# A four-layer graph network on 1,354 nodes: step 2's mask product on GpSimd, its kept sums as a column of ones, step 1's sums in halves

### What does this kernel compute?

```python
def _adj_from_feats(Xa, W1, W2, W3):
    logits = (Xa @ W1) @ W2 @ (Xa @ W3).T / TAU          # 1354 x 1354
    idx = jnp.argsort(-logits, axis=1)
    csum = jnp.cumsum(softmax(take_along_axis(logits, idx, 1)), axis=1)
    k_i = jnp.sum(csum < 0.9, axis=1) + 1
    keep = ...                                           # the k_i largest, earlier columns first among equals
    return softmax(where(keep, logits, -inf), axis=1)

for s in range(2):
    A = _adj_from_feats(Xa, W1, W2, W3)
    Xf, Xb, Xa = Rf @ Xf, Rb @ Xb, A @ Xa                # Xf, Xb: row- and column-normed adjacency
    Z = Z + (Xf @ U1[s] + Xb @ U2[s] + Xa @ U3[s])
Y = layernorm(X + Z) * gamma + beta                      # layer 4 then takes relu(layernorm(x + Y))
```

### What was edited?

In step 1 the turned weights and the rows are held as a high half (rounded to fp32r) and a low half (the rest). ScalarE's copy writes the high half of the weights, VectorE subtracts it from PSUM to give the low half, GpSimd splits the rows earlier, and each float32 matmul becomes three of type fp32r. In step 2 the mask product of the first ten tiles goes to GpSimd, the last stays on VectorE; the scan's constant of one is read from PSUM in float32 and no longer from SBUF in bf16; the kept sum is column 257 of the product, from a column of ones beside the rows; a tile's output is added three tiles later and not two, and layer 4's input parts move by one tile.

```diff
 # GpSimd
+            pool.wait_ge(xa_made, NT)
+            for t in range(NT):
+                r = rows(t)
+                pool.wait_ge(h_ready, 2 * NT + t + 1)
+                ch.link(nc.gpsimd.tensor_copy(h_high[0:r, t, :], h[0:r, t, :]))
+                ch.tell(nc.gpsimd.tensor_tensor(h_low[0:r, t, :], h[0:r, t, :], h_high[0:r, t, :], ALU.subtract),
+                        h_split)
...
+            for t in range(NT - 1):
+                r = rows(t)
+                pool.wait_ge(compared, t + 1)
+                ch.tell(nc.gpsimd.tensor_tensor(probs[0:r, t, :], masked[0:r, :], probs[0:r, t, :], ALU.mult),
+                        product_ready)
 # TensorE
-                pe.wait_ge(masked_ready, m + 1)
+                pe.wait_ge(*((product_ready, t + 1) if step else (masked_ready, t + 1)))
...
-                    product(bank(out_bank(m), r, D), [(pT[0:rows(jt), m % 2, jt, 0:r], h[0:rows(jt), jt, :])
-                                                      for jt in range(NT)]).then_inc(ax_made, 1)
+                    if step:
+                        pairs = [(pT[0:rows(jt), m % 2, jt, 0:r], h_wide[0:rows(jt), jt, :]) for jt in range(NT)]
+                    else:
+                        pe.wait_ge(pT_low_ready, 3 * m + 3)
+                        pe.wait_ge(h_split, NT)
+                        pairs = []
+                        for jt in range(NT):
+                            high, low = (w[0:rows(jt), m % 2, jt, 0:r] for w in (pT_high, pT_low))
+                            vh, vl = (v[0:rows(jt), jt, :] for v in (h_high, h_low))
+                            pairs += [(high, vh), (high, vl), (low, vh)]
+                    product(bank(out_bank(m), r, D + step), pairs).then_inc(ax_made, 1)
 # ScalarE
-                    act.wait_ge(masked_ready, NT + t - 1)
+                    act.wait_ge(scanned, t - 1)
 # VectorE, step 1: the low halves follow the row cuts, two tiles behind
-            for t in range(NT):
-                keep_few(t)
+            for t in range(NT + 2):
+                if t < NT:
+                    keep_few(t)
+                if t >= 2:
+                    weights_low(t - 2)      # three subtractions from PSUM and a small fourth
 # VectorE, step 2
-            def keep(t):
+            unit = ps[:, 7, 0:1]
+            def scan_ties(t):
                 dve.wait_ge(other_ready, t + 1)
-                ch.link(V.tensor_tensor_scan(order[0:r, :], ones[0:r, :].broadcast_to([r, N]), other[t % 2][0:r, :],
-                                             S["spare"][0:r, t:t + 1], ALU.mult, ALU.add))
-                ch.link(V.scalar_tensor_tensor(masked[0:r, :], row, ts, order[0:r, :], ALU.subtract, ALU.is_gt))
-                ch.tell(V.scalar_tensor_tensor(row, masked[0:r, :], 1.0, row, ALU.mult, ALU.mult,
-                                               accum_out=S["kept"][0:r, t:t + 1]), masked_ready)
-                ch.link(V.reciprocal(S["kinv"][0:r, t:t + 1], S["kept"][0:r, t:t + 1]))
+                ch.tell(V.tensor_tensor_scan(order[0:r, :], unit[0:r, :].broadcast_to([r, N]), other[t % 2][0:r, :],
+                                             S["spare"][0:r, t:t + 1], ALU.mult, ALU.add), scanned)
+            def mark_kept(t):
+                if t >= 1:
+                    dve.wait_ge(product_ready, t)
+                ch.tell(V.scalar_tensor_tensor(masked[0:r, :], row, ts, order[0:r, :], ALU.subtract, ALU.is_gt),
+                        compared)
+                if t == NT - 1:
+                    V.tensor_tensor(row, masked[0:r, :], row, ALU.mult).then_inc(product_ready, 1)
             def add_attended(t):
                 dve.wait_ge(ax_made, NT + t + 1)
+                ch.link(V.reciprocal(S["kinv"][0:r, t:t + 1], ps[0:r, out_bank(NT + t), D:D + 1]))
...
             for k in range(NT):
-                keep(k)
-                if k >= 2:
-                    add_attended(k - 2)
-                if k == 6:                  # and 7, 8: layer 4's input of the first tiles
+                scan_ties(k)
+                if k >= 3:
+                    add_attended(k - 3)
+                if k == 7:                  # and 8, 9: layer 4's input of the first tiles
...
+                mark_kept(k)
             finish_part(1, PARTS[1])
+            add_attended(NT - 3)
             layer3_input(PARTS[1][0:2])
             add_attended(NT - 2)
```

More of the change, by code:

```diff
@@ L88, in gnn_stack @@
         xres, scratch_parts = shared("xres", [P, NT, D], "scratch_parts")
-        h = sb("h", [P, NT, D])
+        h_wide = sb("h", [P, NT, D + 1])
+        h = h_wide[:, :, 0:D]
         y, y_parts = shared("y", [P, NT, D], "y_parts")
@@ L154, in gnn_stack @@
         pT = gT[:].rearrange("p (s t n) -> p s t n", s=2, t=NT)
+        pT_high = gT_parts[:].rearrange("p (s t n) -> p s t n", s=2, t=NT)
+        pT_low = scratch_parts[:].rearrange("p (s t n) -> p s t n", s=2, t=NT)
+        h_high = wide_parts[:, 0:NT * D].rearrange("p (t n) -> p t n", t=NT)
+        h_low = wide_parts[:, NT * D:2 * NT * D].rearrange("p (t n) -> p t n", t=NT)
         wsaT = yflat[:, 0:C * D].rearrange("p (c n) -> p c n", c=C)
@@ L246, in gnn_stack @@
         masked_ready = sem("masked_ready")
+        scanned = sem("scanned")
+        compared = sem("compared")
+        product_ready = sem("product_ready")
+        unit_set = sem("unit_set")
         threshold_ready = sem("threshold_ready")
@@ L250, in gnn_stack @@
         pT_ready = sem("pT_ready")
+        pT_low_ready = sem("pT_low_ready")
+        h_split = sem("h_split")
         ax_made = sem("ax_made")
@@ L429, in _ @@
             ch.tell(nc.gpsimd.memset(hh1[:, :, D:D + 1], 1.0), ones_set)
+            ch.tell(nc.gpsimd.memset(h_wide[:, :, D:D + 1], 1.0), unit_set)
             pool.wait_ge(l0_in, 16 * 3)
@@ L668, in turn_weights @@
                     if job >= 5 - step:
-                        pe.wait_ge(pT_ready, 3 * m + g - (4 - step))
+                        pe.wait_ge(pT_ready if step else pT_low_ready, 3 * m + g - (4 - step))
                     for q, jt in enumerate(group):
@@ L783, in _ @@
             pe.wait_ge(back_added, NT)
+            pe.wait_ge(unit_set, 1)
             weights_times(1)
@@ L1029, in turned_weights @@
                     src = ps[:, b, 0:k * P].rearrange("p (q n) -> p q n", n=P)[:, :, 0:r]
-                    ins = nc.scalar.copy(pT[:, m % 2, group[0]:group[0] + k, 0:r], src)
+                    dst = pT if step else pT_high
+                    ins = nc.scalar.copy(dst[:, m % 2, group[0]:group[0] + k, 0:r], src)
                     if k == len(group):
@@ L1035, in turned_weights @@
                         jt = group[-1]
-                        ch.tell(nc.scalar.copy(pT[0:rows(jt), m % 2, jt, 0:r],
+                        ch.tell(nc.scalar.copy(dst[0:rows(jt), m % 2, jt, 0:r],
                                                ps[0:rows(jt), b, k * P:k * P + r]), pT_ready)
@@ L1664, in keep_few @@
                 ch.tell(V.reciprocal(S["kinv"][0:r, t:t + 1], S["kept"][0:r, t:t + 1]), masked_ready)
-            def keep(t):
+            unit = ps[:, 7, 0:1]
+            def scan_ties(t):
+                r = rows(t)
+                dve.wait_ge(other_ready, t + 1)
+                ch.tell(V.tensor_tensor_scan(order[0:r, :], unit[0:r, :].broadcast_to([r, N]), other[t % 2][0:r, :],
+                                             S["spare"][0:r, t:t + 1], ALU.mult, ALU.add), scanned)
+            def mark_kept(t):
                 r = rows(t)
                 row, ts = probs[0:r, t, :], S["tstar"][0:r, t:t + 1]
-                dve.wait_ge(other_ready, t + 1)
-                ch.link(V.tensor_tensor_scan(order[0:r, :], ones[0:r, :].broadcast_to([r, N]), other[t % 2][0:r, :],
-                                             S["spare"][0:r, t:t + 1], ALU.mult, ALU.add))
-                ch.link(V.scalar_tensor_tensor(masked[0:r, :], row, ts, order[0:r, :], ALU.subtract, ALU.is_gt))
-                ch.tell(V.scalar_tensor_tensor(row, masked[0:r, :], 1.0, row, ALU.mult, ALU.mult,
-                                               accum_out=S["kept"][0:r, t:t + 1]), masked_ready)
-                ch.link(V.reciprocal(S["kinv"][0:r, t:t + 1], S["kept"][0:r, t:t + 1]))
+                if t >= 1:
[4 more added lines that the diff above has]
+                    V.tensor_tensor(row, masked[0:r, :], row, ALU.mult).then_inc(product_ready, 1)
             def show_threshold():
@@ L1720, in _, with weights_low @@
             settle_few()
-            for t in range(NT):
-                keep_few(t)
+            def weights_low(t):
+                r = rows(t)
+                for g, group in enumerate(GROUPS):
+                    job = 3 * t + g
+                    dve.wait_ge(pT_ready, job + 1)
+                    b = job % 5
+                    full = [jt for jt in group if rows(jt) == P]
+                    k = len(full)
+                    some = slice(group[0], group[0] + k)
```

(26 more changed lines are left out.)

### What does the profiler show before the change?

The page is one execution under the profiler, slowest core; times in us unless marked ns, Lnnn a source line. Parts: engine busy times, 40 slices in busy tenths (PEclk is TensorE's granted clock), DMA queues, the critical chain, the costliest instruction groups (busy, mean ns, idle before and its releaser), DMA issues.

```text
span 796.7 us, 8081 instructions
## 1 busy us (share of the span) xinstructions
PE 688.5 (86%) x2744; PEld 456.0 (57%) x2744; DVE 539.7 (68%) x1183; ACT 398.0 (50%) x631; POOL 21.5 (3%) x40
## 2 busy tenths in 40 slices
PE   3999999999986599998899579999997178688797
PEld 2755764578844348885554234444442167577697
DVE  6323338844556876001889999798999799997763
ACT  4391239700354704432879989760004677675300
POOL 1300000020000000000000000000000400000000
PEclk9999999999999999999999879999999589899999
DMA  8400000000000000000000200000002000000001
GB/s 322 173 11 0 1 27 1 0 27 21 26 24 0 0 2 1 1 1 0 0 1 0 47 0 0 1 0 0 1 0 75 9 1 1 0 1 0 1 21 51
DMA packets 13976, 16.94 MB, mean 21 GB/s; under 512 B 3962, under 2 KB 12578, under 8 KB 13932
## 3 DMA queue, kind: packets, MB, share of 16 engines
q1 hardware_dynamic: 13244, 16.00, 6.0%
q10 hardware_dynamic: 688, 0.39, 0.2%
HBM read 13.62 MB, written 2.77 MB: 21 GB/s over the span
## 4 chain that ended last, share of the span: by engine, by line
PE 57%; DVE 26%; ACT 12%; issue 3%; DMA 1%; DVEq 0%; ACTq 0%
PE ps L461 44%; DVE xres L1672 4%; ACT waste L994 4%; PE ps L809 4%; ACT waste L996 3%; DVE probs L1336 2%; DVE cand L1532 2%; DVE xres L1674 2%; DVE probs L1675 2%; PE ps L499 2%; PE ps L671 2%; PE ps L816 2%; DVE cand L1326 2%; PE ps L587 1%; DVE xres L1527 1%
## 5 line engine op out<-in xcount | busy, mean ns | idle before, releaser
L1365 DVE SCALAR_TENSOR_TENSOR xres<-probs,stat 128x1354 f32<-128x1354 f32 x72 | 112.3, 1625 | 0.0
L461 PE MATMUL ps<-h,gT 128*128 128x256 f32 (+3 forms) x484 | 111.8, 388 | 0.1
L461 PE MATMUL ps<-adjT,h 128*128 128x512 f32 (+3 forms) x264 | 103.2, 549 | 5.8 <-ACT probs L975 4.1
L461 PE MATMUL ps<-wide,adjT 128*128 128x512 f32 (+3 forms) x242 | 106.0, 594 | 0.0
L461 PEld LDWEIGHTS ps<-h,gT 128*128 128x128 f32 (+3 forms) x484 | 91.2, 192 | 14.5 <-ACT gT L1036 0.3
L461 PEld LDWEIGHTS ps<-adjT,h 128*128 128x128 f32 (+1 forms) x264 | 49.9, 191 | 55.2 <-issue 41.5
L461 PEld LDWEIGHTS ps<-wide,adjT 128*128 128x128 f32 (+3 forms) x242 | 45.3, 187 | 59.7 <-issue 59.7
L994 ACT ACTIVATE waste<-probs,stat 128x1354 bf16<-128x1354 f32 (+1 forms) x38 | 54.2, 1425 | 32.4 <-DVE stat L1361 31.4
L671 PE MATMUL ps<-ident,probs 128*128 128x128 f32 (+3 forms) x242 | 34.2, 298 | 31.9 <-DVE probs L1675 30.9
L461 PE MATMUL ps<-wb,y 128*128 128x512 f32 (+1 forms) x88 | 41.7, 616 | 15.1 <-ACT wide L1061 13.5
L461 PE MATMUL ps<-wide,probs 128*128 128x257 f32 (+3 forms) x242 | 53.4, 380 | 0.0
(11 more groups left out here) (254 smaller groups left out, 1082.0 us busy)
## 6 DMA issues: line engine op xcount, KB each, us to landing
probs<-in_adj SPq DMA_DIRECT2D x10, 677.0 KB, 15.6
wb<-in_L_gnn_U SPq DMA_DIRECT2D x6, 256.0 KB, 2.9
x_rows<-xres SPq DMA_DIRECT2D x10, 128.0 KB
wide<-x_rows SPq DMA_DIRECT2D x1, 1280.0 KB
out_rows<-xres SPq DMA_DIRECT2D x10, 128.0 KB
xres<-in_x SPq DMA_DIRECT2D x2, 512.0 KB, 5.3
probs<-in_adj SPq DMA_DIRECT2D x1, 391.4 KB
wb<-in_L_gnn_weight ACTq DMA_DIRECT2D x1, 256.0 KB, 4.0
```

Of the source, the lines that this page charges most:

```text
L461: last = pe.matmul(dst, lhsT, rhs, start=(k == 0), stop=(k == len(pairs) - 1))
L1365: V.scalar_tensor_tensor(dumps[t % 2], probs[:, t, :], limit[:, t:t + 1], probs[:, t, :], ALU.is_ge, ALU.mult, accum_out=S["mass"][:, t:t ...
```

### What were the times without the change?

| | before |
|---|---|
| median of 3 runs | 801.36 us |
| profiled execution, its own time | 798.58 us |
| its span | 796.7 us |
| PE / DVE / ACT / POOL busy | 688.5 / 539.7 / 398.0 / 21.5 us |
| mean granted TensorE clock | 0.956 |

### Did it help?

Run time went down by 1.7%.

| | before | after |
|---|---|---|
| median | 801.55 us (801.01 to 802.19) | 788.29 us (786.38 to 789.72) |
| ratio, 95% interval | | 0.9833 (0.9807 to 0.9858) |
| profiled execution, its own time | 798.58 us | 789.3 us |
| its span | 796.7 us | 787.5 us |
| DVE / POOL busy | 539.7 / 21.5 us | 546.6 / 61.9 us |

A second measurement, told with the experiments, gave 789.43 us and 0.9864 (0.9842 to 0.9885). The change saves 10 to 13 us. The two traces differ by 9.2 us only: the profiled execution of before was 3 us faster than its median, that of after 1 us slower than its own.

The account below looks back on a forecast made before the run. The prediction took TensorE to pace step 1 and a two-tile loop through GpSimd's product to pace step 2 at 7.5 us a tile. Its sum was 801.4 - 6.4 - 5 = 790 us; it predicted 789.5 us, range 781 to 797 us.

Parts of the forecast that it names:

- Step 1's term: Step 1, paced by TensorE: 8.7 us saved over eleven tiles, about 2.3 us lost before the first product, 6.4 us gained.
- The saving of 0.79 us a tile: TensorE's product in step 1: 33 fp32r matmuls of 0.12 us take 3.96 us, where the float32 product takes 4.75 us.
- the wait of the first product for VectorE's low halves: Start of step 1: the first product must wait for VectorE's added subtractions, about 2.3 us lost.
- The loop of step 2: Step 2: GpSimd's product 3.3 us, turn to marks 5.54, VectorE 6.15; 15.0 us for two tiles, gaining about 2 us.
- Step 2: The stretch paced by VectorE at 7.75 us a tile: about 5 us gained, from the loop and layer 4's input parts.
- parts of layer 4's input that would fill VectorE's new waits: Step 2: layer 4's input parts find room in VectorE's new waits, some 3 us more gained.
- The feared way to slower: Step 2: GpSimd's product cannot run beside the scan, loop 18 us, near 807 us; slower by over 0.2%: chance 0.07.

### Why the prediction came out near the time, and where its terms were off

The forecast was 789.5 us; the measured medians are 788.29 and 789.43 us. The closeness is partly luck, as one term was too small by 2 us and another too large by about as much.

- *The main cause.* The time fell because of step 1. With its halves alone the kernel took 791.69 us, a ratio of 0.9893 to the kernel before, 8.6 us of the 10 to 13. TensorE paced that step, and three fp32r matmuls cost less than the one float32 matmul they replace: 3.90 us a tile against 4.75. With step 2's part alone the time was 799.70 us, a ratio of 0.9998, no difference that can be measured; on top of step 1's part it brought the medians down by another 2 to 3 us.
- *Step 1's term was too small.* The prediction put the gain at 6.4 us; the trace has 8.43 us. The saving of 0.79 us a tile, taken from layer 4's matmuls of 0.12 us, was close (0.85). The step that failed was the wait of the first product for VectorE's low halves, put at 2.3 us on top of the old start: it came to 1.03 us (3.73 us from the turn's start against 2.70). VectorE had three tiles' rows cut before the first copies were done and stood idle for 2.40 us, so the low halves followed close behind the copies.
- *The loop of step 2 was right.* Taking the mask product off VectorE, 1.6 us a tile, looked like 16 us. The prediction said that a loop over two tiles would set the pace at 15.0 us instead: GpSimd's product, TensorE's turn, ScalarE's copies and its marks of the weights equal to the threshold, then VectorE's scan of the marks, its output of an earlier tile and its compare. The trace shows 15.01 us, and so does that of the second measurement, with VectorE idle for 13.9 us of the step in wait of marks. The agreement to the hundredth is luck: GpSimd's product took 3.05 us and not 3.3, and 0.3 us of hand-offs between engines were not in the sum. That this loop is the limit was shown by cutting it: with the marks of tile t+2 issued ahead of the copies of tile t the scans came every 6.14 us and the kernel took 780.03 us, 7 to 9 us less. The same order in the kernel before, where VectorE's own 7.75 us ruled, gave a ratio of 1.0010. The freed VectorE time was thus not lost to contention; it sat behind an order of ScalarE's work that had cost nothing until GpSimd joined.
- *Step 2 had no term for its end.* The prediction gave it 5 us, 2 us of them from the loop and 3 us from parts of layer 4's input that would fill VectorE's new waits. From the first scan to the last the time did fall by 4.9 us (83.68 to 78.82), and the two tiles with parts of that input before the next scan gave 3.2 us of it. But from the last scan to layer 4's product it rose from 36.56 to 38.46 us, for which the sum had nothing (it was 34.8 to 36.6 us in three traces with the old step 2, 36.6 to 38.6 us in four with the new one in its own order). So the stretch shrank by 2.96 us in this trace (120.24 to 117.28), and by 4.15 us in that of the second measurement. One more tile's output is left to add after the last scan than before; whether that is the reason was not tried. Step 2 was thus forecast too large by 1 to 2 us in the traces, and by 2 to 3 us in the medians.
- *The feared way to slower exists, and the PSUM constant shuts it.* The prediction's rival was a scan and a GpSimd product that exclude one another, at 807 us. With the scan's constant in SBUF again the kernel took 802.72 us, a scan that met a product showed up to 5.88 us and a product that met a scan up to 5.76 us; with the constant in PSUM every scan takes 3.03 or 3.04 us and no product over 3.07 us. The Trainium skill says the same under "SBUF — State Buffer", section "Who interferes with whom": a VectorE instruction with two SBUF inputs contends with a GpSimd instruction that reads SBUF, one with at most one SBUF input, outside the 2-port performance modes, does not, and the shared port pair is an exclusive lock, so that the order of issue decides who blocks. This trace agrees, with 5.88 against 3.04 us.

What stays open: in step 2's part alone, 2.27 us of issue stood between the write of the scan's constant and the first scan, and in no other trace. The two measurements of the whole change differ by 1.1 us at the medians.

### What carries over to other kernels?

Before moving work off the engine that sets the pace, follow one tile's hand-offs around to its next use of the same buffer: an engine added to that loop adds its full time and its waits there, even when every engine alone has room. Then look at the in-order queue of each engine in the loop for work that waits behind another tile's and need not; here one reordering was worth 7 to 9 us after the offload, where the offload's part of the change alone gave nothing that could be measured, and nor did the reordering alone. Where GpSimd is to read SBUF beside a VectorE instruction with two inputs, try one of these in PSUM: here it saved 13 to 17 us.

### What did the runs show of the hardware?

GpSimd's product of 128 x 1354 float32 took either 3.05 or 2.58 us, and this went by the tile's number, even or odd, and not by what VectorE did. The timeline of GpSimd after, tiles 4, 6 and 7:

```profile
656.73 3.05 POOL L475 TENSOR_TENSOR probs<-xres,probs 128x1354 f32<-128x1354 f32 x1 [6.18 <-DVE xres L1718]
...
672.47 3.06 POOL L475 TENSOR_TENSOR probs<-xres,probs 128x1354 f32<-128x1354 f32 x1 [6.96 <-DVE xres L1718]
682.97 2.58 POOL L475 TENSOR_TENSOR probs<-xres,probs 128x1354 f32<-128x1354 f32 x1 [7.45 <-DVE xres L1718]
```

The last ran wholly beside a scan (682.86 to 685.90) and is a short one. With the constant back in SBUF tile 4's product took 3.06 us with no scan beside it. A row of weights is 5,416 bytes, no multiple of 16, so the starts of even and odd tiles differ by 8 bytes modulo 16; whether that is the reason was not tried. Against VectorE's 1.57 us for the same product, which there also summed the row, GpSimd takes 1.6 to 1.9 times as long; the Trainium skill, "GPSIMD Engine Reference", section "4.1 Engine selection", puts two-input operations there at about twice VectorE's time, and the trace comes out a little under that.

The scan takes 3.04 us for 1354 columns whether its constant is bf16 in SBUF or float32 in PSUM, when nothing stands in its way.

TensorE's clock entered the loop of step 2 together with its turn. The round after the one shown above took 15.74 us (654.95 to 670.69), because its turn took 2.61 us and not 1.42:

```profile
659.83 2.61 PE L697 MATMUL ps<-ident,probs 128*128 128x128 f32 x11 [2.82 <-POOL probs L475]
```

The granted clock was 0.50 during this turn (1.2 GHz, the lower of its two levels) and 1.00 during the turn at 644.82. TensorE had stood idle for 2.82 us; in the trace of the second measurement it stood idle for 2.83 us before the same turn, which then took 1.42 us, so what made the clock fall is not shown. Before the change turns of 2.6 us occurred too (691.57 and 702.77), while VectorE set the pace.
